# Batch 1's products moved among the first score pairs, and gate and up projection kept as 16-bit integers

**Profile.** One profiled execution on the slowest core, in us unless ns is written; L12 is line 12 of the kernel. 1 busy time (PEld: TensorE's weight loads), 2 busy tenths in 40 slices (PEclk: granted clock), 3 DMA queues, 4 the chain that ended last, 5 costly groups with the idle time before them and its releaser, 6 DMA issues.

```text
span 458.5 us, 5664 instructions
## 1 busy us (share of the span) xinstructions
PE 400.9 (87%) x1986; PEld 221.0 (48%) x1986; DVE 300.8 (66%) x557; ACT 236.3 (52%) x465; POOL 91.8 (20%) x65
## 2 busy tenths in 40 slices
PE   8899998917895896878799999879999999999994
PEld 7586897416872676663322222323235444444441
DVE  4779866699878789463978888692044643564344
ACT  3854454697443567332047777577834443424330
POOL 5029730000016677220800000040000000000000
PEclk9999998965999799998859999999999999999998
DMA  7945000000006000044046000000101011010200
GB/s 237 233 118 179 2 0 1 0 0 2 0 1 183 1 1 1 1 137 139 8 130 140 1 2 1 3 1 2 47 24 46 32 37 44 28 42 26 70 0 23
DMA packets 24449, 22.32 MB, mean 49 GB/s; under 512 B 9519, under 2 KB 18869, under 8 KB 24421
## 3 DMA queue, kind: packets, MB, share of 16 engines
q1 hardware_dynamic: 23592, 21.34, 17.0%
q0 software_dynamic: 160, 0.39, 0.3%
q10 hardware_dynamic: 669, 0.23, 0.2%
HBM read 18.12 MB, written 3.70 MB: 48 GB/s over the span
## 4 chain that ended last, share of the span: by engine, by line
PE 68%; DVE 16%; ACT 5%; POOL 5%; issue 4%; POOLq 0%; DVEq 0%; ACTq 0%
PE ps L1229 13%; PE ps L1240 12%; PE ps L1133 6%; PE ps L1034 5%; PE ps L1121 5%; PE ps L987 3%; PE ps L916 3%; PE ps L1110 3%; PE ps L994 2%; PE ps L1021 2%; POOL reg L508 2%; ACT reg L770 2%; DVE nm L1662 2%; PE ps L955 2%; POOL reg L479 1%
## 5 line engine op out<-in xcount | busy, mean ns | idle before, releaser
L1662 DVE TENSOR_REDUCE nm<-ps 128x2 f32<-128x1024 f32 x64 | 76.1, 1220 | 20.3 <-PE ps L1110 19.8
L770 ACT ACTIVATE reg<-ps 128x512 f32<-128x512 f32 x128 | 69.0, 600 | 32.2 <-PE ps L1121 32.1
L1745 DVE TENSOR_TENSOR reg<-reg,ffnT 128x512 f32<-128x512 f32 x64 | 42.8, 690 | 49.7 <-ACT reg L814 35.5
L814 ACT ACTIVATE reg<-ps,cols 128x512 f32<-128x512 f32 x64 | 43.6, 687 | 59.2 <-PE ps L1229 59.2
L1229 PE MATMUL ps<-xT,wreg 128*128 128x512 f32 x128 | 61.7, 608 | 0.0
L1240 PE MATMUL ps<-reg,wreg 128*128 128x512 f32 x128 | 57.8, 595 | 0.0
L1121 PE MATMUL ps<-prep,Kst 50*128 50x512 bf16 x128 | 39.8, 397 | 4.1 <-ACT reg L770 4.0
L479 POOL TENSOR_TENSOR reg<-reg,sr 128x1232 f32<-128x1232 f32 x16 | 35.9, 2249 | 22.8 <-DVE sr L1430 12.6
L1034 PE MATMUL ps<-vreg,reg 128*128 128x128 f32 x320 | 39.9, 282 | 0.0
L1034 PEld LDWEIGHTS ps<-vreg,reg 128*128 128x128 f32 x320 | 38.6, 199 | 0.7 <-issue 0.7
L1240 PEld LDWEIGHTS ps<-reg,wreg 128*128 128x128 f32 x128 | 23.9, 190 | 29.3 <-issue 27.8
(11 more groups left out here) (205 smaller groups left out, 576.3 us busy)
## 6 DMA issues: line engine op xcount, KB each, us to landing
ffnT<-probs_d SPq DMA_DIRECT2D x16, 256.0 KB, 3.1
wreg<-in_L_ffn_w SPq DMA_DIRECT2D x1, 2048.0 KB, 8.9
qk_stacks<-reg SPq DMA_DIRECT2D x8, 192.0 KB, 2.9
prep<-qk_stacks SPq DMA_DIRECT2D x6, 192.0 KB, 3.8
Kst<-qk_stacks SPq DMA_DIRECT2D x6, 192.0 KB, 4.5
wreg<-in_L_xattn_w_q SPq DMA_DIRECT2D x2, 512.0 KB, 6.8
wreg<-in_L_xattn_w_k SPq DMA_DIRECT2D x2, 512.0 KB, 7.8
wreg<-in_L_xattn_w_v SPq DMA_DIRECT2D x2, 512.0 KB, 7.9
```

What stands on the lines that cost most here:

```text
L770: act.activation(Eb[:, n % NE, :], ps[:, e_bank("scores", n), :], ACT.Exp, scale=SH ** -0.5)\
L814: act.activation(hT[:, y % 2, c, :], ps[:, 2 + n % 2, :], ACT.Relu, bias=cols[:, y % E * EC + c:y % E * EC + c + 1]).then_inc(m_relu, 1)
L1662: dve.tensor_reduce(nm[:, it % 2, 2 * p:2 * p + 2, t], ps[:, bank:bank + 2, :], AX.X, ALU.max, negate=True).then_inc(a_max, 1)
L1745: dve.tensor_tensor(hT[:, y % 2, c, :], hT[:, y % 2, c, :], pbc[:, y % PB], ALU.mult).then_inc(m_scaled, 1)
```

**Timings so far.**

| | before |
|---|---|
| time, median of 3 runs | 460.26 us |
| time of the profiled execution | 460.26 us |
| its span | 458.5 us |
| granted clock of TensorE, mean | 0.939 |
| TensorE busy | 400.9 us (87%) |
| VectorE busy | 300.8 us (66%) |
| ScalarE busy | 236.3 us (52%) |
| GpSimd busy | 91.8 us (20%) |
| share of TensorE in the chain that ended last | 68% |
| share of VectorE in it | 16% |

**Reference program.**

```python
x = x + tanh(g_xattn[0]) * L0_xattn(layernorm(x), ctx, ctx, w_q, w_k, w_v, w_o)     # 16 heads of 64
x = x + tanh(g_ffn[0]) * L0_ffn(layernorm(x), w_gate, w_up, w_down)                 # quantized, 384 wide
x = x + tanh(g_xattn[1]) * L1_xattn(ctx, layernorm(x), mask, w_q, w_k, w_v, w_o)    # masked, 16 heads of 64
x = x + tanh(g_ffn[1]) * L1_ffn(layernorm(x), conv_w, conv_b, wqkv, ...)            # conv, attention, 8 experts

# L0_ffn; act_qdq: scale = max|x| over the whole tensor / 32767, x = round(x / scale) * scale
x = act_qdq(x)
up = act_qdq(x @ lpbq_dequant(w_up).T)
gate = act_qdq(x @ lpbq_dequant(w_gate).T)
sig = fixed_qdq_u16(sigmoid(gate))
gate = act_qdq(gate * sig)
o = act_qdq(gate * up)
return o @ lpbq_dequant(w_down).T

# L1_ffn: a convolution of three taps along the tokens, then self attention (16 heads of 8, 512 keys)
x = conv(x) + conv_b
q, k, v = split(x @ wqkv.T + bqkv)
attn = softmax(q @ k.T / sqrt(8)); x = layernorm(x + (attn @ v) @ wo.T + bo)
probs = softmax(x @ gate_w + gate_b)
moe = sum_e probs[e] * (relu(x @ w1[e] + b1[e]) @ w2[e] + b2[e]); x = layernorm(x + moe)
```

**Modification.** G16 and U16 are 16-bit integer views of other tiles, which one pass each now writes; the sum and the subtraction of a rounding constant go. Products of VO jobs, transposes and convolution change places, and so do bank numbers, the value bias (add_v), and some waits. The maximum over U is taken in two halves. Empty lines are left out.

```diff
--- before.py
+++ after.py
@@ -8,6 +8,7 @@
 AX = mybir.AxisListType
 F32 = mybir.dt.float32
 BF16 = mybir.dt.bfloat16
+I16 = mybir.dt.int16
 RMAX = bass.bass_isa.ReduceOp.max
 EPS = 1e-5
@@ -147,6 +148,10 @@
         PT = reg[:, NP * HKP:(NP + 2) * HKP].rearrange("p (n k) -> p n k", n=2)
         G, U, SIG = (reg[:, i * FC * T * P:(i + 1) * FC * T * P] for i in range(3))
         HALF_F = FC * T * P // 2
+        G16 = vreg[:, 0:HALF_F].bitcast(I16)
+        U16 = G[:, 0:HALF_F].bitcast(I16)
         INV = 32
         NE = 8
         Eb = reg[:, 0:NE * S].rearrange("p (n t) -> p n t", n=NE)
@@ -246,10 +251,10 @@
             return TR_ORDER.index((n, b))
-        CBANK = [[0, 1, 2, 0, 1], [7, 4, 5, 6, 7]]
+        CBANK = [[0, 1, 2, 0, 1], [7, 4, 5, 7, 6]]
         def tr_bank(n, b):
-            return CBANK[b][0] if n == 3 else {(0, 0): 2, (2, 0): 3}.get((n, b), 7)
+            return CBANK[b][0] if n == 3 else {(0, 0): 2, (1, 1): 6, (2, 0): 3}.get((n, b), 7)
         JOBS = ([("ctx", 0, 0)] + [("Q", 0, i) for i in range(2)] + [("K", 0, i) for i in range(3)]
@@ -268,7 +273,7 @@
         VO1_JOBS = JOBS.index(("VO", 1, 0))
-        LATER = {0: range(VO1_JOBS + 1, VO1_JOBS + 3), 1: range(VO1_JOBS + 3, len(JOBS))}
+        LATER = {0: (VO1_JOBS + 1,), 1: (VO1_JOBS + 2,), 2: range(VO1_JOBS + 3, len(JOBS))}
         def piece(i):
@@ -303,7 +308,7 @@
         for step in range(-3, GROUPS):
             if step >= 0:
                 SLOTS_E += [("scores", 4 * step), ("scores", 4 * step + 1)]
-            SLOTS_E += [{19: ("turn", 0), 24: ("x1", 0)}[step]] if step in (19, 24) else []
+            SLOTS_E += [{19: ("turn", 0), 25: ("x1", 0)}[step]] if step in (19, 25) else []
             if step >= 0:
                 SLOTS_E += [("scores", 4 * step + 2), ("scores", 4 * step + 3)]
             if step % 4 == 1 and (step + 3) // 4 < B * QUADS:
@@ -657,7 +662,7 @@
                 for i in range(T + lag):
                     if l and i == 0:
                         ln(2, 1)
-                    if l and i == 3:
+                    if l and i == 2:
                         tr(2, 1, xT[:, S:2 * S])
                     if l and i == T + 1:
                         ln(3, 0)
@@ -711,13 +716,15 @@
             cross(0)
+            for i in range(FIRST_JOBS, FIRST_JOBS + 3):
+                job(i)
             ln(1, 1)
-            for i in range(FIRST_JOBS, MID_JOBS):
+            for i in range(FIRST_JOBS + 3, MID_JOBS):
                 job(i)
-            tr(1, 0, xT[:, 0:S])
+            act.preload_act_table_set("sigmoid_and_others")
+            for b in range(B):
+                tr(1, b, xT[:, b * S:(b + 1) * S])
             for i in range(4 * FC):
-                if i == 1:
-                    tr(1, 1, xT[:, S:2 * S])
                 n, half, c = piece(i)
                 at = c * T * P + half * 512
                 act.wait_ge(f_mm, i + 1)
@@ -725,14 +732,12 @@
             for n in range(2):
                 at = slice(n * HALF_F, (n + 1) * HALF_F)
                 act.wait_ge(f_qg, n + 1)
-                act.activation(SIG[:, at], G[:, at], ACT.Sigmoid, scale=fs[:, 17:18]).then_inc(f_sig, 1)
+                act.activation(SIG[:, at], G16[:, at], ACT.Sigmoid, scale=fs[:, 17:18]).then_inc(f_sig, 1)
             act.preload_act_table_set("natural_log_exp_and_others")
             job(MID_JOBS)
             job(MID_JOBS + 1)
             act.wait_ge(f_inv, 1)
-            act.activation(U, U, ACT.Copy, scale=fs[:, INV + 2:INV + 3], bias=ROUND).then_inc(f_qu, 1)
-            act.wait_ge(f_qu, 1)
-            act.activation(U, U, ACT.Copy, bias=-ROUND).then_inc(f_qu, 1)
+            act.activation(U16, U, ACT.Copy, scale=fs[:, INV + 2:INV + 3]).then_inc(f_qu, 1)
             for i in range(MID_JOBS + 2, MID_JOBS + PAIRS):
                 job(i)
             act.wait_ge(f_inv, 2)
@@ -824,7 +829,7 @@
                     exponential(4 * step + 1)
                     if step == 19:
                         gate(0, "turn")
-                    elif step == 24:
+                    elif step == 25:
                         gate(0, "x1")
                     exponential(4 * step + 2)
                     exponential(4 * step + 3)
@@ -852,7 +857,7 @@
             def tr(n, b, src):
                 k = tr_i(n, b)
-                if k:
+                if k and (n, b) != (1, 1):
                     pe.wait_ge(tr_ev, k)
                 for t in range(TB):
                     last = pe.transpose(ps[:, tr_bank(n, b), t * P:(t + 1) * P], src[:, b * TB + t, :], ident[:])
@@ -938,7 +943,7 @@
                 last.then_inc(prep_mm, 1)
-            def conv(b, stage, qk=range(2)):
+            def conv(b, stage, taps=range(3), qk=range(2)):
                 tbank, cbank, qbank, kbank, vbank = CBANK[b]
                 if stage == 0:
                     ln_ready(3, b)
@@ -951,9 +956,10 @@
                     tr(3, b, xn)
                 elif stage == 1:
                     pe.wait_ge(tr_ev, tr_i(3, b) + 1)
-                    for k in range(3):
+                    for k in taps:
                         last = pe.matmul(ps[:, cbank, :], convT[:, k, :], xTp[:, b, k:k + S], start=(k == 0), stop=(k == 2))
-                    last.then_inc(c_mm, 1)
+                    if k == 2:
+                        last.then_inc(c_mm, 1)
                 elif stage == 2:
                     pe.wait_ge(c_ev, b + 1)
                     for q in qk:
@@ -1001,12 +1007,12 @@
                         if l == 0 and i == 0:
                             ln_ready(0, 1)
                             tr(0, 1, xn)
+                        if l and i == 2:
+                            ln_ready(2, 1)
+                            tr(2, 1, xn)
                         if l:
                             for n in LATER.get(i, ()):
                                 job(n)
-                        if l and i == 3:
-                            ln_ready(2, 1)
-                            tr(2, 1, xn)
                     if lag <= i < T + lag:
                         j = i - lag
                         u = l * T + j
@@ -1056,12 +1062,10 @@
                 job(i)
-            pe.wait_ge(f_qx, 1)
-            tr(1, 0, xn)
+            for b in range(B):
+                pe.wait_ge(f_qx, b + 1)
+                tr(1, b, xn)
             for i in range(4 * FC):
-                if i == 2:
-                    pe.wait_ge(f_qx, 2)
-                    tr(1, 1, xn)
                 n, half, c = piece(i)
                 if i in (0, FC):
                     pe.wait_ge(tr_ev, tr_i(1, half) + 1)
@@ -1157,7 +1161,7 @@
                 last.then_inc(a_s1 if it <= LAST_PV else a_ott, 1)
-            idle_products(8, bank=3)
+            idle_products(18, bank=3)
             pe.wait_ge(v_ev, 1)
             pe.wait_ge(part[0], 3)
             pe.wait_ge(part[1], 3)
@@ -1253,32 +1257,36 @@
                     last.then_inc(m_t, 1)
-            def keep_busy(step):
-                pe.matmul(ps[:, 4 if step < -3 else 5, 0:2 * P], ident[:], xT[:, 0:2 * P], start=True, stop=True)
+            def keep_busy():
+                pe.matmul(ps[:, 5, 0:2 * P], ident[:], xT[:, 0:2 * P], start=True, stop=True)
             for step in range(-LEAD, GROUPS + 3):
                 if step == -LEAD:
                     conv(1, 0)
-                    conv(1, 1)
-                elif step == -LEAD + 1:
-                    conv(1, 2, qk=(1,))
+                    conv(1, 1, taps=(0, 1))
+                if step == -LEAD + 2:
+                    pe.wait_ge(qk_ev, 1)
                 if step == -3:
-                    pe.wait_ge(v_ev, B)
                     pe.wait_ge(qk_ev, 2)
                 if 0 <= step < GROUPS:
                     shifted_scores(step, 0)
                 if step + LEAD < GROUPS:
                     max_scores(step + LEAD, 0)
-                if -5 <= step < 0:
-                    keep_busy(step)
+                if step == -LEAD:
+                    conv(1, 1, taps=(2,))
+                elif step == -LEAD + 1:
+                    conv(1, 2, qk=(0,))
+                elif step == -LEAD + 2:
+                    conv(1, 3)
+                elif step < 0:
+                    keep_busy()
                 if 0 <= step < GROUPS:
                     shifted_scores(step, 1)
-                if step in (19, 24):
-                    gate(0, {19: "turn", 24: "x1"}[step])
+                if step in (19, 25):
+                    gate(0, {19: "turn", 25: "x1"}[step])
                 elif step == 20:
                     gate(0, "wo")
                 elif 6 <= step <= 22 and step % 4 == 2 or step in (27, 30, 34):
@@ -1289,19 +1297,17 @@
                     shifted_scores(step, 2)
                 if 1 <= step <= GROUPS:
                     pv(step - 1)
-                if step == -LEAD:
-                    conv(1, 2, qk=(0,))
-                elif step == -LEAD + 1:
-                    conv(1, 3)
                 if step + LEAD < GROUPS:
```

(34 more changed lines are left out.)

**After the run.** New time over old: 0.9888, so faster.

The changed kernel took 456.11 us, the median of ten runs (451.90 to 459.18), against 460.06 us for the kernel before (458.85 to 463.10). The ratio is 0.9888, with a 95% interval of 0.9853 to 0.9922: 1.1% faster, where 8.3 us, or 1.8%, were forecast. A ratio here is not the quotient of the two medians, which differ by 3.95 us or 0.9%, about half of the forecast. The runs of the changed kernel are spread over 7 us, where most of those before lie within 2 us.

What follows compares the result with a forecast made beforehand. Three stretches were taken as each bound by a chain, not one full engine: quantizing, second cross attention, start of the last attention. 2.2 + 3.3 + 2.5 + 0.3 = 8.3 us saved gave 452.0 us, range 448 to 457.

Steps and rivals of the forecast that it cites:

- 2.2 us in the quantizing: Quantizing: one integer pass replaces two per gate half, joined transposes leave the products, sigmoid table comes earlier; 2.2 us saved.
- 3.3 in the second cross attention: Second cross attention: spreading value-output groups and normalizing batch 1 before the third mask brings it 3.3 us forward.
- 2.5 at the start of the last attention: Start of last attention: two fewer convolution passes ahead save 1.4 us, filling the gap 3 us; 2.5 us taken.
- 0.3 from a later turn of x1: Turning x1 later was to give 0.3 us.
- the gate passes keep their rate: Quantizing on VectorE: if the integer pass keeps 0.96 us, 2.0 us go; at the reduction's rate only 0.7 us.
- the turn of x that left the run of products: Quantizing: the joined transposes take their 0.60 us out of the run of products.
- normalizing batch 1 before the third mask product: Second cross attention: this, with spreading the value-output groups, should bring it 3.3 us forward.
- the fifth tile at the full clock: Second cross attention: turned batch 1 holds the fifth tile, at the lower clock 4.46 us against some 2.3 us.
- the cycle of 6 us a tile: Later cross attention tiles: VectorE and GpSimd cycle at 6 us a tile, so an earlier start passes through whole.
- filling the gap in the row maxima: Start of last attention: filling the gap saves 3 us, of which 1.2 us of VectorE work comes back partly in step 0.
- the row maxima start earlier: Start of last attention: first row maximum, at 212.85 us behind six convolution passes, gains 1.4 us from two fewer.
- The rival I named: Moved products make gaps, TensorE stays at lower clock through cross tiles and first score steps: 464 us; slower 0.05.

Runs made afterwards that it cites:

- the quantizing part: Kernel before with only 16-bit integers, joined transposes, earlier sigmoid table and the maximum over U in halves: 457.92 us, ratio 0.9912.
- the cross attention's part alone: Kernel before with only value-output products spread behind tiles 0 to 2 and batch 1 normalized and turned earlier: 463.96 us, ratio 1.0048.
- the last attention's part alone: Kernel before with only batch 1's products between first score pairs, 18 idle products ahead, value bias in step 0, later x1: 461.39 us, ratio 1.0000.

**Why the prediction was right in its range and wrong in its parts.**

The forecast was 452.0 us, from four gains: 2.2 us in the quantizing, 3.3 in the second cross attention, 2.5 at the start of the last attention and 0.3 from a later turn of x1. The range was 448 to 457 us and the result is 456.11 us, near its slower end: about half of the forecast gain came. The terms are read below as distances between the same instructions in two traces, and two executions of the changed kernel were traced.

**Main cause.** The measured gain of 1.1% is, as far as the runs can tell, that of the quantizing part. With that part alone on the kernel before it took 457.92 us (ratio 0.9912, interval 0.9868 to 0.9955), with the whole change 456.11 us (0.9888, 0.9853 to 0.9922). With the cross attention's part alone it took 463.96 us (1.0048), with the last attention's part alone 461.39 us (1.0000): alone neither gave anything, although both moved their work forward. What they won was met by two VectorE operations held behind GpSimd and by stretches of TensorE's lower clock.

**Quantizing: forecast 2.2 us, measured 3.1** (1.5 in the first trace of the changed kernel, where part of the projection products ran at the lower clock: 24 of them in 11.90 us instead of 10.56). The term was too small. That the gate passes keep their rate was right: 0.98 us each with integer output. The Trainium skill, page "VectorE: DVE Perf Modes", section "What auto-detection actually checks", states that an operation with one source runs at two results a cycle when source and destination are in SBUF and their dimensions allow it; 1,536 columns in 0.98 us agree, against 1.1 ns per column for a reduction. With the 16-bit integers and the halved maximum alone the trace was 1.8 us ahead at the maximum over U. Of the other 1.3 us, 0.5 are the turn of x that left the run of products, for which 0.60 us were forecast. What I missed is 0.8 us ahead of the first product: ScalarE now copies the first weights before it waits for the normalization. Before, TensorE waited 1.83 us for that copy, then ran 16 weight products partly at the lower clock in 3.72 us, and came late to the turn of x; with the whole part they take 2.36 us with no pause ahead of them.

**Second cross attention: forecast 3.3 us, measured 2.0, of which this part's own share is smaller.** From the first mask product to the fourth shift of the scores by their maximum, two steps of VectorE on a tile's scores, the kernel before takes 28.99 us, the changed one 26.98. The step that failed was normalizing batch 1 before the third mask product. In the kernel before that normalization took 1.8 us; now its first operation fell beside GpSimd's mask addition of 3.23 us and took 2.54 us instead of 0.25, so the third mask product came 0.5 us later relative to the first, not earlier, although its scores were ready. Some 0.9 us were won by the second shift. The other 1.2 us came from the fifth tile at the full clock, 2.31 us instead of 4.46. But the quantizing part alone, with this code as before, already wins 1.2 us there by a change of clock (27.83 us), and the cross attention's part alone only 0.5 us (28.49), so the forecast move is not shown to have brought them. With the held operation out of GpSimd's way the stretch took 26.23 us, 2.8 us less than before. That the cycle of 6 us a tile hands an earlier start through was right: shifts 4 to 8 keep their lead to 0.1 us.

**Last attention: forecast 2.5 us; in the traces between plus 2.3 and minus 1.3.** Relative to the fourth shift, the first trace of the changed kernel gains 2.3 us up to row maximum 25 (87.73 us between the two, from 155.73 to 243.46, against 90.02 before) and the second loses 1.3 (91.32). The step that failed was filling the gap in the row maxima. The gap did go: from the first row maximum to the eighth it took 8.3 us instead of 10.4. But the cast behind the eighth was held for 2.13 us instead of 0.31 and gave 1.8 us of it back. That the row maxima start earlier, relative to the fourth shift, held in the first trace (2.1 us) and not in the second (0.2 us), where TensorE ran at the lower clock among the last tiles. The low stretch behind the cast then lasted as long as before in one trace and longer in the other. The 0.3 us for the later turn of x1 no run takes alone.

**The sum.** I added the gains as if TensorE's clock, outside the places I had read, would stay as it was. It did not. From 295 to 318 us and from 318 to 345 us, where before showed 1.00 twice, the changed kernel showed 0.85 and 0.94 in the first trace and 0.93 and 1.00 in the second, and lost 4.0 and 1.2 us of its lead from row maximum 25 to the end. So did the kernels with only the cross attention's or the last attention's part, which lost 3.6 and 3.1 us there, and the one with neither operation held, which lost 2.9; those with the quantizing part or the integers alone lost nothing. The moved turn of x1 does not explain the place: the cross attention's part alone leaves the code there as before. Elsewhere the clock gave: with the integers alone and the code as before, row maxima 9 to 25 took 21.1 us instead of 23.6. What decides where the clock falls in one execution and not in the next stays open, and with one or two traces of a kernel a good part of each term may be the clock's: the last attention's differs by 3.6 us between two traces of the same kernel.

**The rival I named,** new gaps with TensorE at the lower clock through the cross tiles and the first score steps, was right in its gaps: TensorE's pause before the turn of batch 1 grew from 1.89 to 2.55 us, and the one of 1.35 us behind the cast is new. It was wrong in the first trace for the cross tiles, whose clock rose to 1.00 from 0.91. With one part alone its direction came true: the cross attention's part by itself made the kernel slower by 0.5%. Its price does not add up as it stands: 2 us for each of four tiles and 0.5 us for each of ten groups are 13 us, which on 452.0 us give 465 us and not 464.

**The held operations cost time.** With batch 1 normalized ahead of the second mask product and GpSimd kept back until the first cast is done, and nothing else changed, the operations took 0.15 and 0.18 us, and the kernel took 452.05 us in four runs (ratio 0.9804, interval 0.9739 to 0.9869). That they wait for GpSimd is shown by this. The two moves shorten their own stretches by 0.75 and 1.95 us against the second trace. That the whole gain over the changed kernel comes from them is not shown: the moves were not tried one by one, and in this trace the clock also stayed full from 153 us to the first exponentials, which the second trace's did not (54.2 us from the fourth shift to the first row maximum there, 51.9 here). By the Trainium skill, page "SBUF — State Buffer", section "Who interferes with whom", VectorE waits for a whole GpSimd instruction that reads SBUF and was issued before its own where its operation has two SBUF inputs or is a copy or cast that takes both ports, and on trn2 reductions never wait. By that rule both the four-column product and the cast wait, and the trace agrees: they end within 0.04 us of GpSimd's operation, while row maxima over scores in SBUF take 1.42 to 1.43 us beside GpSimd and 1.44 us without. One case differs, and there the measurement decides: in the kernel before, the cast began at 224.45 us inside a GpSimd operation on 128 columns (224.38 to 225.00 us) and was done in 0.31 us.

**What to carry to other kernels.**

Before a small VectorE operation is moved, look at what GpSimd does at its new place: one of 0.15 us took 2.5 us here. The trace of the kernel before already had such a case, an operation on four columns of 2.10 us beside GpSimd. When a change shortens several stretches, test each alone and read it by distances between the same instructions in both traces, since stretches of lower clock elsewhere can hide or double a gain of 1%; the parts alone show which distances the clock changed without any change of code. A pause of TensorE can cost twice, itself and products at the lower clock behind it: 1.83 us and then 16 products in 3.72 us instead of 2.36. It need not: a pause of 2.55 us was followed by the lower clock with the cross attention's part alone and by the full clock in both traces of the whole change.

**What the hardware showed that I had not expected.**

- A product of 128 x 4 numbers took 2.54 us and a cast of 128 x 16 took 2.13 us, where the same instructions take 0.15 to 0.31 us; both ended with the GpSimd operation beside them.
- The same program ran in 451.9 to 460.2 us in 20 runs, with mean granted clocks of 0.961 to 0.943. Two traces of it have lower stretches of different lengths (0.73 and 0.66 between 220 and 245 us, 0.85 and 0.93 between 295 and 318 us), and the second has one in the cross attention (0.97 between 140 and 200 us) that the first has not. The kernel before, in 31 runs beside the experiments, ran in 458.74 to 465.17 us, the shorter at mean clocks of 0.939 to 0.943, those near 465 us mostly at 0.932.
- A 128 x 1536 conversion from float32 to 16-bit integers took 0.98 us, as long as an addition that writes float32 (0.96 us).
